# Making 36 of 64 count blocks and turning the others, with fp16 copies of the counts and degrees summed by TensorE

### Which function is being tuned?

```python
h = jnp.maximum(_layernorm(x, axis=-1), 0.0)
xp = jnp.transpose(h, (2, 0, 1))
x_avg = xp.mean(axis=1)
x_norm = x_avg / jnp.maximum(jnp.linalg.norm(x_avg, axis=-1, keepdims=True), 1e-12)
sim_flat = ((x_norm @ x_norm.T + 1.0) * 0.5).reshape(-1)
adj = (sim_flat + gumbel[:, 0] > 1.0 - sim_flat + gumbel[:, 1]).reshape(n, n)
adj_sym = jnp.clip(adj + adj.T, 0.0, 1.0)
nmask = jnp.clip(adj_sym + jnp.eye(n), 0.0, 1.0)
common = nmask @ nmask.T                      # symmetric, whole numbers
valid = adj_sym * (common > 1.0) > 0
struct = jnp.where(valid, common / common.max() * common, 0.0)
W = adj * struct
deg = W.sum(axis=0)
dinv = jnp.where(deg > 0, deg ** (-0.5), 0.0)
Wn = dinv[:, None] * W * dinv[None, :]
xw = jnp.einsum('nbt,to->nbo', xp, weight)    # weight is the (128, 128) input
out = x + jnp.transpose(jnp.einsum('sd,sbt->dbt', Wn, xw) + bias, (1, 2, 0))
```

### Which lines change?

`common` is symmetric. For block row s TensorE now makes only the blocks at and right of the diagonal; the blocks left of it are turned (a matmul with an fp16 identity) from fp16 copies of the earlier rows, which ScalarE keeps in `counts`. The edges of all rows but the last are products of that copy and `adj`. The second path over `adj_t` is gone: the degrees are one-column matmuls of the weight parts with a column of ones, into PSUM. All weight parts are made ahead of the degrees' clamp. `z` of A21 is scaled by VectorE in one instruction where ScalarE had four, and the first pair runs its products in the order of the others.

```diff
-                act.activation(edges_t[:, s % 2], ps[:, s % 3], ACT.Relu, bias=c_outside[:, 0:1]).then_inc(edges_t_ready, 1)
...
-                act.activation(squares[:], edges_t[:, s % 2], ACT.Square, scale=EDGE_STEP,
-                               accum_out=degree[:, place_of(s):place_of(s) + 1]).then_inc(degree_ready, 1)
+            def keep_counts(s):
+                act.wait_ge(common_done, s + 1)
+                act.copy(counts[:, s], ps[:, s % 2]).then_inc(counts_ready, 1)
...
-            for s in range(S - 2):
+            keep_counts(0)
+            square_edges(0)
+            for s in range(1, S):
+                if s < S - 1:
+                    keep_counts(s)
+                round_weights(s - 1)
                 square_edges(s)
-                round_weights(s)
-                turned_edges(s)
-                sum_degree(s)
-            turned_edges(S - 2)
-            sum_degree(S - 2)
+            round_weights(S - 1)
...
             high_left(0, P1)
-            scale_first(0, range(KS, S), z_a12_ready)
-            high_left(0, P2)
             act.wait_ge(dinv_turned, 1)
             act.copy(dinv_t[0:S], ps[0:S, 1, P:2 * P]).then_inc(dinv_t_ready, 1)
-            scale_first(1, range(0, 2), z_second_ready)
+            scale_first(1, range(KS, S), z_second_ready)
+            high_left(0, P7)
             keep_u1(0)
-            scale_first(1, range(2, S), z_second_ready)
-            high_left(0, P7)
+            scale_first(0, range(KS, S), z_a12_ready)
+            high_left(0, P6)
+            high_left(0, P2)
             high_left(0, P5)
-            high_left(0, P6)
...
-                dve.tensor_tensor(edges[:, s % 2], ps[:, s % 3], adj[:, s], ALU.mult).then_inc(edges_ready, 1)
+                if s < S - 1:
+                    dve.wait_ge(counts_ready, s + 1)
+                    dve.tensor_tensor(edges[:, s % 2], counts[:, s], adj[:, s], ALU.mult).then_inc(edges_ready, 1)
+                else:
+                    dve.wait_ge(common_done, s + 1)
+                    dve.tensor_tensor(edges[:, s % 2], ps[:, s % 2], adj[:, s], ALU.mult).then_inc(edges_ready, 1)
...
+            between = {1: ((0, T1),), 2: ((0, T3), (0, T2)), 3: ((0, T4), (1, T1)), 4: ((1, T3),),
+                       5: ((1, T2), (1, T4)), 6: ((2, T1),), 7: ((2, T3),)}
+            for s in range(S):
                 weigh(s)
                 if s:
                     parts(s - 1, 0)
                     parts(s - 1, 1)
...
-            dve.tensor_scalar(col_v[:], degree[:], DEG_MIN, None, ALU.max).then_inc(col_v_ready, 1)
-            dve.tensor_scalar(has_edge[:], degree[:], DEG_NONE, None, ALU.is_gt).then_inc(has_edge_ready, 1)
-            weigh(S - 1)
+            parts(S - 1, 0)
+            parts(S - 1, 1)
+            sum_parts(LAST, T3)
+            dve.wait_ge(degree_done, 1)
+            dve.tensor_scalar(col_v[:], degree, DEG_MIN, None, ALU.max).then_inc(col_v_ready, 1)
...
+            dve.tensor_tensor(rows(z[:, A21]), rows(first_y[1][:, 0:H]), dinv[:, 0:KS].unsqueeze(2).to_broadcast([P, KS, P]),
+                              ALU.mult).then_inc(z_a11_ready, 1)
...
                 for half in HALVES:
-                    mm = pe.matmul(ps[:, s % 3, half], nmask[:, c, s * P:s * P + P], nmask[:, c, half],
+                    cols = slice(max(half.start, s * P), half.stop)
+                    if cols.start < cols.stop:
+                        mm = pe.matmul(ps[:, s % 2, cols], nmask[:, c, s * P:s * P + P], nmask[:, c, cols],
...
+            def turn_counts(s):
+                pe.wait_ge(counts_ready, s)
+                for c in range(s):
+                    mm = pe.matmul(ps[:, s % 2, c * P:c * P + P], counts[:, c, s * P:s * P + P], ident_h[:],
+                                   start=(c == 0 and s >= KS), stop=True, skip_group_check=True)
+                mm.then_inc(common_done, 1)
+            def sum_columns(s):
+                first = (B11, B21)[s % 2]
+                for part in range(2):
+                    pe.wait_ge(parts_ready, parts_done(s) - 1 + part)
+                    for t in range(S):
+                        block = right[:, part, s // 2, first + t // KS, t % KS * P:t % KS * P + P]
+                        mm = pe.matmul(degree[:, place_of(t):place_of(t) + 1], block, ones_h[:], ...)
...
-                for k in FIRST:
+                for k in STEADY:
                     run(0, k)
...
             for s in range(1, S):
-                if s >= 3:
-                    pe.wait_ge(edges_t_ready, s - 2)
+                if s >= 2:
+                    pe.wait_ge(counts_ready, s - 1)
                 for c in range(S):
                     common_step(s, c)
+                if s >= 5:
+                    project(2, 0, range(2 * s - 10, 2 * s - 8))
+                turn_counts(s)
+                if s >= 3:
+                    sum_columns(s - 3)
+                if s >= 5:
+                    keep_busy(8)
+            for s in range(S - 3, S):
+                sum_columns(s)
+                if s == S - 3:
+                    project(2, 0, range(6, S))
                 if s < S - 1:
-                    keep_inside(s - 1)
-            pe.wait_ge(w_lo_ready, 1)
-            project(2, 0)
-            pe.wait_ge(edges_ready, S - 2)
-            pe.wait_ge(edges_t_ready, S - 2)
-            project(3, 1, range(0, KS))
-            keep_busy(40)
-            pe.wait_ge(last_degree, 1)
+                    keep_busy(14)
+            keep_busy(8)
+            pe.wait_ge(edges_ready, S)
+            pe.wait_ge(col_v_ready, 1)
+            pe.wait_ge(has_edge_ready, 1)
+            project(3, 1, range(0, S, 2))
+            keep_busy(6)
             pe.wait_ge(live_ready, 1)
```

More of the change, by code:

```diff
@@ L20 @@
 Y_SCALE = 0.5 / (W_TOP * H_SCALE)
-COMMON_MAX = 1024.0
 EDGE_STEP = 2.0 ** -5
@@ L25 @@
 DEG_NONE = 2 * EDGE_SCALE
-OUTSIDE = 2 * COMMON_MAX
 ROUNDER = 1024.0
@@ L44 @@
 STEADY = (P1, P7, P6, P2, P5, P3, P4)
-FIRST = (P1, P2, P7, P6, P5, P3, P4)
 HI_ORDER = (P1, P2, P7, P5, P6, P3, P4)
@@ L113, in gnn_program @@
         ident_bf = keep("ident_bf", [P, P], BF16)
-        inside_bf = keep("inside_bf", [P, P], BF16)
-        c_outside = keep("c_outside", [P, 1])
+        ident_h = keep("ident_h", [P, P], F16)
+        ones_h = keep("ones_h", [P, 1], F16)
         ones = keep("ones", [P, P])
@@ L148, in gnn_program @@
         inv_norm = keep("inv_norm", [P, S])
-        degree = keep("degree", [P, S])
         degree_n = keep("degree_n", [P, S])
@@ L171, in gnn_program @@
         rounded = place(r + 19 * ROW, "rounded", [P, 2, N], F16)
-        edges_t = place(r + 20 * ROW, "edges_t", [P, 2, N], F16)
-        squares = place(r + 21 * ROW, "squares", [P, N], F32)
-        last_squares = place(r + 22 * ROW, "last_squares", [P, N], F32)
+        counts = place(r + 20 * ROW, "counts", [P, S, N], F16)
         left_q = place(r + 16 * ROW, "left_q", [P, 2, 5, W4], F16)
@@ L221, in y_bank @@
             return ps[:, 2 if b == 3 else 3]
+        degree = ps[:, 2, 0:S]
         F_BANK = ps[:, 2, 0:H]
@@ L249, in order_of @@
         def order_of(p):
-            return FIRST if p == 0 else STEADY if p < FIRST_COUPLED else DEEP if deep(p) else COUPLED
+            return STEADY if p < FIRST_COUPLED else DEEP if deep(p) else COUPLED
         def kinds_of(p, order):
+            if p == 0:
+                return STEADY
             return [k for k in order if not odd_of_couple(p) or k != P2 and (k != P3 or not deep(p))]
@@ L356, in gnn_program @@
         edges_ready = sem("edges_ready")
-        inside_done = sem("inside_done")
-        edges_t_ready = sem("edges_t_ready")
         weights_ready = sem("weights_ready")
         rounded_ready = sem("rounded_ready")
-        degree_ready = sem("degree_ready")
         parts_ready = sem("parts_ready")
@@ L373, in gnn_program @@
         unscale_ready = sem("unscale_ready")
-        last_edges_t = sem("last_edges_t")
-        last_degree = sem("last_degree")
+        counts_ready = sem("counts_ready")
+        degree_done = sem("degree_done")
         dinv_turned = sem("dinv_turned")
@@ L559, in _ @@
             load(6, 6)
-            sp.wait_ge(z_second_ready, S)
+            sp.wait_ge(z_second_ready, KS)
+            sp.wait_ge(z_a11_ready, 2)
             load(7, 7)
@@ L591, in _ @@
             pool.tensor_copy(ident_bf[:], ident[:]).then_inc(consts_ready, 1)
-            pool.tensor_scalar(inside_bf[:], ident[:], OUTSIDE, None, ALU.mult).then_inc(consts_ready, 1)
-            pool.memset(c_outside[:], -OUTSIDE).then_inc(consts_ready, 1)
+            pool.tensor_copy(ident_h[:], ident[:]).then_inc(consts_ready, 1)
+            pool.memset(ones_h[:], 1.0).then_inc(consts_ready, 1)
             for tile, value in ((c_eps, EPS), (c_neg, -1.0), (c_half, H_SCALE / 2), (c_three, 1.5 * H_SCALE)):
@@ L801, in high_left @@
                 elif of == A22:
-                    act.wait_ge(z_second_ready, S)
+                    act.wait_ge(z_second_ready, KS)
```

(89 more changed lines are left out.)

### What did one profiled run look like?

The page is one execution under the profiler, slowest core; times in us unless marked ns, Lnnn a source line. Parts: engine busy times, 40 slices in busy tenths (PEclk is TensorE's granted clock), DMA queues, the critical chain, the costliest instruction groups (busy, mean ns, idle before and its releaser), DMA issues.

```text
span 819.4 us, 14798 instructions
## 1 busy us (share of the span) xinstructions
PE 792.1 (97%) x5283; PEld 470.6 (57%) x5286; DVE 694.9 (85%) x1236; ACT 653.3 (80%) x1170; POOL 134.4 (16%) x233
## 2 busy tenths in 40 slices
PE   2999999989999999999999999999999999999997
PEld 0444474545565666666666666666666666666664
DVE  6999877997778888888888888888888888888876
ACT  3889759986888888888888888888888888888760
POOL 3777572000001000000000000000010101010100
PEclk9999999999999999999999999999999999999999
DMA  8999940064548365656565656566666656563432
GB/s 333 420 420 420 428 186 1 2 205 105 155 129 231 78 184 126 189 121 193 125 190 131 185 131 181 139 171 149 161 154 155 154 156 158 152 163 95 90 67 103
DMA packets 37896, 142.06 MB, mean 173 GB/s; under 512 B 3896, under 2 KB 4288, under 8 KB 36800
## 3 DMA queue, kind: packets, MB, share of 16 engines
q1 hardware_dynamic: 29040, 109.66, 36.5%
q0 software_dynamic: 8640, 31.46, 22.7%
q10 hardware_dynamic: 144, 0.00, 0.0%
HBM read 76.09 MB, written 65.02 MB: 172 GB/s over the span
## 4 chain that ended last, share of the span: by engine, by line
PE 77%; DVE 13%; ACT 4%; issue 2%; POOL 2%; DMA 1%; SPq 0%; ACTq 0%; DVEq 0%; POOLq 0%
PE ps L1886 51%; PE ps L1919 8%; PE ps L1953 7%; DVE halves L1094 4%; DVE halves L1086 4%; PE ps L1859 3%; PE ps L1860 3%; PE ps L1861 3%; POOL noise L644 2%; DMA x_most<-in_x_dram 1%; ACT edges_t L894 1%; DVE mean_var L1096 1%; ACT weights L882 1%; PE ps L1827 1%; ACT adj_t L875 0%
## 5 line engine op out<-in xcount | busy, mean ns | idle before, releaser
L1886 PE MATMUL ps<-right,left 128*128 128x512 f16 x2004 | 453.1, 379 | 3.3 <-ACT u L861 1.2
L1886 PEld LDWEIGHTS ps<-right,left 128*128 128x128 f16 x2004 | 194.8, 98 | 215.3 <-ACT u L861 2.2
L961 ACT ACTIVATE z<-ps,dinv_y 128x128 f32<-128x128 f32 x472 | 128.4, 384 | 43.2 <-PE ps L1861 43.2
L820 ACT CAST left<-z 128x512 f16<-128x512 f32 x189 | 112.0, 625 | 25.0 <-DVE z L1305 13.5
L1329 DVE TENSOR_TENSOR left<-z,left 128x512 f16<-128x512 f32 x189 | 125.6, 682 | 0.7 <-ACT left L820 0.7
L1859 PE MATMUL ps<-w_hi,h_hi 128*128 128x128 f16 x496 | 86.3, 219 | 0.0
L1860 PE MATMUL ps<-w_lo,h_hi 128*128 128x128 f16 x496 | 86.3, 219 | 0.0
L1861 PE MATMUL ps<-w_hi,h_lo 128*128 128x128 f16 x496 | 86.3, 219 | 0.0
L1733 PE MATMUL ps<-x_most,ident 128*128 128x512 f32 x166 | 74.9, 614 | 11.6 <-ACT x_most L720 11.6
L759 ACT ACTIVATE h<-x,norms 128x1024 f32<-128x1024 f32 x62 | 77.2, 1246 | 6.3 <-POOL h_lo L656 4.5
L1292 DVE TENSOR_TENSOR h_lo<-h,h_hi 128x1024 f16<-128x1024 f32 x60 | 73.1, 1219 | 9.3 <-ACT h_hi L766 9.3
(11 more groups left out here) (225 smaller groups left out, 1130.1 us busy)
## 6 DMA issues: line engine op xcount, KB each, us to landing
x<-in_x_dram SPq DMA_DIRECT2D x64, 512.0 KB, 5.2
out_dram<-x SPq DMA_DIRECT2D x61, 512.0 KB, 4.5
out_dram<-result POOLq DMA_DIRECT2D x60, 512.0 KB, 6.2
x_most<-in_x_dram SPq DMA_DIRECT2D x27, 1024.0 KB, 17.9
x_most<-in_L_gnn_gumbel_dram SPq DMA_DIRECT2D x8, 1024.0 KB, 20.9
x_end<-in_x_dram SPq DMA_DIRECT2D x4, 1024.0 KB, 19.0
out_dram<-result SPq DMA_DIRECT2D x2, 512.0 KB, 2.6
x_most<-in_x_dram SPq DMA_DIRECT2D x2, 256.0 KB, 3.0
```

The costliest lines, as they stand in the source:

```text
L820: act.copy(left[:, left_slot(p, k), k, 0], z[:, place_in_z(p, of)]).then_inc(left_hi_ready, 1)
L961: mul = act.activation(z[:, of, c % KS * P:c % KS * P + P], y_bank(b)[:, c * P:c * P + P], ACT.Copy, scale=dinv_y[:, c:c + 1])
L1886: mm = pe.matmul(bank(BANK[k]), left[:, left_slot(p, k), k, left_part, i * P:i * P + P], right[:, right_half, i, RIGHT[k]], start=(k in OP ...
```

### What were the times without the change?

| | us |
|---|---|
| median of 3 runs | 821.62 (821.56 to 822.49) |
| profiled execution | 821.34, its span 819.4 |
| PE busy | 792.1 (97%) |
| DVE busy | 694.9 (85%) |
| ACT busy | 653.3 (80%) |
| POOL busy | 134.4 (16%) |

### What was expected?

TensorE runs almost without a gap from P3 of the first pair, so the gain is what leaves the road to it: P3 near 178.8 instead of 181.86, 3.1 us less; 821.6 - 3.1 = 818.5 us, range 816.3 to 821.2.

### Did it help?

The edit hardly moved the run time (-0.25%).

Over 13 runs of each, the median went from 821.58 to 819.67 us (818.28 to 820.77). The ratio is 0.9975, 95% interval 0.9968 to 0.9983: 1.9 us faster, where 3.1 had been forecast. The profiled execution is the fastest of the 13: 818.28 us, span 816.3.

A forecast was written before the change was run, and what follows sets the result against it.

The forecast's parts named there:

- the early weight parts: First pair: nearly all right parts are ready when it starts; no separate size given.
- the cover of the copy of U1: First pair: product P7 fills the wait for U1; no separate size given.
- one copy left over: First pair, P1 to P3: one bank copy still adds 0.7 us.
- 13.8 us for the stretch: First pair, P1 to P3: 60 matmuls, 13.1 us, plus 0.7; P1 near 165.0, P3 near 178.8.
- ScalarE's scaling of 8 blocks for 12: First pair: ScalarE scales 8 blocks, not 12; no separate size given.
- Up to the clamp of the degrees: Count stage: no gain; VectorE's work falls from 26.65 to 25.7 us, clamp still ends near 160.3.
- the slower start (copy, then product): Start of the edge products: copy, then product, puts the start about 1 us later.
- The steady pairs: After the first pair: they keep the 3.1 us gained by P3, giving 818.5 us.
- The step that failed: clamp to P1: Clamp to reciprocal: last edge product gone, about 0.7 us less projection time; P1 near 165.0 instead of 165.68.
- the projection put ahead of the turn of the live column: Between clamp and P1: takes back part of the 0.7 us saved; no size given.
- the fall of the clock: Thin TensorE stretch halves the clock; first pair's 13.1 us take 26, total about 829; slower overall 0.10.
- its milder case: Edge products: mixed fp16 by bf16 takes 1.22 us, gives back 3.8, ends near 821.9; no chance of its own.

The follow-up runs named there:

- fillers: The changed kernel with extra unread 512-column matmuls in TensorE's idle gaps of the last three count rows and last degree sums; 818.56 us, again 818.57.

### Why was the prediction right in direction and range, and too large?

**The cause of the gain.** The kernel went from 821.58 to 819.67 us because the first pair of batches runs without most of its waits: from the start of its product P1 to that of P3 it takes 13.87 us instead of 16.18. Two things do that together and neither alone. With the new order P1, P7, P6, P2, P5 there is another product behind P1 and P6, which must be copied out of their PSUM bank (P7 covers the copy of P1's, U1, and P2 that of P6's, U2), and with all weight parts and T3 made before the degrees, P7 can start at once. Only the wait for the last copy, 0.68 us, is left. With the new count stage but the old first pair, P1 to P3 took 16.18 us and the kernel 821.62; with the old count stage and the new first pair 16.40 and 821.96, P7 then waiting 1.25 us for T3. The prediction had this step right: it gave the early weight parts, the cover of the copy of U1 and one copy left over, and 13.8 us for the stretch. It also named ScalarE's scaling of 8 blocks for 12; that was never changed without the order, so its share is not shown.

**Up to the clamp of the degrees.** The prediction expected no gain: VectorE's work would fall by 1.0 us, from 26.65 to 25.7, and the slower start (copy, then product) would take about 1 us. Between the last masks and the clamp its busy time fell by 1.9 us, from 27.19 to 25.30, and the first edge product came 2.05 us later, about half of it the copy and the rest ScalarE's bias passes, which the copy had to wait for. So both sizes were too small by half, and they nearly cancel by luck. The stretch became 0.48 us shorter, 31.43 for 31.91, which was missed and is small. The edge product takes 0.68 us from the fp16 copy, where it took 1.22 from PSUM. The Trainium skill, page "VectorE: DVE Perf Modes", section "The perf-mode tier table (the rule you actually need)", has `tensor_tensor` at double rate for bf16 operands in SBUF and at single rate with any operand in PSUM. The trace agrees, and here one operand is fp16 and the other bf16.

**The steady pairs.** They kept the gain, as was said: P3 to the end of the span took 637.54 us before and 637.62 after.

**The step that failed: clamp to P1.** The prediction took 0.7 us off it, because the last edge product no longer stands before the reciprocal, less the projection put ahead of the turn of the live column, for which it gave no size, and it assumed the full clock unless the clock falls for the first pair. The stretch measured 5.51 us in place of 5.38, so 0.13 longer. The edge product's part came true: `live` is written 0.85 us earlier behind the clamp (0.84 us for 1.69). But TensorE then still has the projection and six unread matmuls to do, and turns the column 1.27 us behind `live` instead of 0.14. That takes 1.13 us of it, and from the turn to P1 another 0.15 is saved. Of the 1.13, 0.57 is the clock: TensorE was granted half clock (0.50, the 1.2 GHz level) from 154 to 161 us, and those projection matmuls ran at half speed. With extra unread matmuls in its gaps ahead of the clamp the clock stayed at 1.00, the turn came 0.70 us behind `live`, the stretch took 4.94 us, and the kernel 818.56 us. So even at full clock it gains 0.44 us and not 0.7, since the work ahead of the turn costs 0.56. With fewer unread matmuls the half clock lasted until 165.3 us, the stretch took 6.89 us, and the kernel 820.65. The prediction saw the fall of the clock as unlikely and as all or nothing: it would double the first pair's 13.1 us and give about 829 us. (By its own terms, 818.5 and 13, that would be 831.5; its milder case, 818.5 and 3.8, would be 822.3 and not 821.9.) In the traces the fall is neither: it came in all four profiles of the new count stage without fillers, lasted 7 us in three of them and 10 in the one with fewer unread matmuls, and was over before the first pair began.

**From the profile to the median.** The profiled run of the change, 818.28 us, is the fastest and would have agreed with the forecast of 818.5; but it started the stage 0.52 us earlier than the run of before, and its mean clock is the highest of the 13 (0.996, as in four others). Over 24 runs of the changed kernel, those with mean clock 0.996 have the median 818.84 and those with 0.990 or 0.992 have 820.43. No run of the second kind was traced, and where they lose their time stays open. A mean clock of 0.990 would be some 16 us at half clock, against 7 in the profiled run; this is an estimate from the means and the spans. The kernel with fewer unread matmuls lost its time between clamp and P1, with 10 us at half clock; 16 us would begin well before 154 us, reach into the first pair or lie in part elsewhere, and which of these it was no run shows. The Trainium skill, page "TensorE: Matmul & The Clock Gate", section "Part 1: The HAM clock gate (the "warmup" mystery)", gives TensorE two states, 1.2 and 2.4 GHz, and says of the warm-up at a kernel's start that it is "run-variable". The traces agree on the levels: windows in which the clock does not change show 1.00 or 0.50. What varies here is a stretch in mid-kernel.

What the account leaves: the terms at full clock are 0.48, 0.44 (5.38 to 4.94) and 2.31, together 3.2 us, and the kernel with fillers is 2.9 us below that of before. Against the changed kernel without fillers the half clock takes 0.9 to 1.1 us by the medians, and 0.4 to 0.6 of it is seen between clamp and P1 in the profiled runs. Where the rest goes is not shown.

### What carries over to other kernels?

Making operands early and reordering what uses them can each be worth nothing and together 2.3 us: where a stage waits in turn for copies and for operands, remove one kind of wait in the trace and read what ends the next one. When a change makes TensorE's work before a serial chain thinner, cost the chain at half clock too. Work that is put ahead of a step others wait for needs a size of its own in the sum: here it cost 0.56 us at full clock and 1.13 as it ran. Look at the mean clock of all runs before taking one profile for the median. Compare traces from an event just ahead of the changed code; here the last masks began between 127.87 and 128.93 us in the profiles, 1.1 us apart.

### What did the runs show of the hardware that was not expected?

One-column matmuls with 128x128 weights of their own are cheap. In the changed kernel's timeline, 16 of them start at 137.74 and the next matmul starts at 138.14, 25 ns each, where matmuls of 128 columns are 55 ns apart:

```profile
137.74 0.54 PE L1822 MATMUL ps<-ones_h,right 128*128 128x1 f16 x16
138.14 1.89 PE L1802 MATMUL ps<-nmask 128*128 128x512 bf16 x8
```

And the clock was granted in full through the four microseconds from 142 to 146 with TensorE busy 2.90 of them, and through 146 to 148 with 1.23 of 2.00; it fell at 154, and what TensorE did before that was busy 0.47, 0.35 and 0.79 of one microsecond each:

```profile
142.00:146.00 4.00, 2.90 (x48) 2.46 (x46) 4.00 (x7) 3.64 (x4) 0.00 (x0) 1.00 0.00 0
146.00:148.00 2.00, 1.23 (x30) 1.06 (x28) 1.97 (x3) 2.00 (x3) 0.00 (x0) 1.00 0.00 0
```
